# Which engine rounds h: ScalarE's second gelu in 28 of 32 slots instead of 20

### What does this kernel compute?

```python
def ffn(x, router_w, up_w, down_w):          # cut to what matters
    w = softmax(einsum('bsd,de->bse', x, router_w))
    topk_w, topk_i = top_k(w, 4); topk_w /= sum(topk_w)
    h = gelu(einsum('bsd,edh->bseh', x, up_w))           # 8 experts x 512
    y = einsum('bseh,ehd->bsed', h, down_w)
    return sum(topk_w[..., None] * take_along_axis(y, topk_i[..., None]), axis=2)

x = x + xattn(layernorm(x), ctx, ctx, Wq, Wk, Wv)        # relu on q, k, v
x = x + ffn(layernorm(x), router_w, up_w, down_w)
```

### Which lines change?

One line changes. `U` is 32, `EXP` 12, `NORM1` 9 and `NORM2` 18.

```diff
-    ACT_HI = [slot for slot in range(U) if slot % 2 == 0 and slot != EXP or slot in (NORM1, NORM1 + 2, NORM2 + 1, NORM2 + 3, NORM2 + 5)]
+    ACT_HI = [slot for slot in range(U) if slot < EXP or slot > NORM2 or slot in (EXP + 2, EXP + 4, NORM2)]
     DVE_HI = [slot for slot in range(U) if slot not in ACT_HI]
```

### What does the profiler show before the change?

The page is one execution under the profiler, slowest core; times in us unless marked ns, Lnnn a source line. Parts: engine busy times, 40 slices in busy tenths (PEclk is TensorE's granted clock), DMA queues, the critical chain, the costliest instruction groups (busy, mean ns, idle before and its releaser), DMA issues.

```text
span 1121.5 us, 18616 instructions
## 1 busy us (share of the span) xinstructions
PE 1081.7 (96%) x5995; PEld 903.5 (81%) x5995; DVE 924.4 (82%) x1857; ACT 656.4 (59%) x1063; POOL 680.6 (61%) x558
## 2 busy tenths in 40 slices
PE   5679999999999999999999999999999999999997
PEld 4668878788887878888787888878788887877866
DVE  6567898988889888898988889898888979887757
ACT  2227556565655656565565756556565655656554
POOL 4134584757558475665847566484756748475683
PEclk8889999999999999999999999999999999999999
DMA  8663524435351543526144352524545262441111
GB/s 170 134 80 62 101 53 81 93 66 104 61 110 50 85 89 72 104 54 111 48 89 89 77 104 52 100 58 86 95 76 104 49 99 64 78 81 41 38 48 48
DMA packets 130111, 89.78 MB, mean 80 GB/s; under 512 B 43680, under 2 KB 112160, under 8 KB 130016
## 3 DMA queue, kind: packets, MB, share of 16 engines
q1 hardware_dynamic: 114032, 61.45, 31.3%
q10 hardware_dynamic: 15408, 26.09, 8.8%
q0 software_dynamic: 576, 1.05, 0.6%
HBM read 46.34 MB, written 4.46 MB: 45 GB/s over the span
## 4 chain that ended last, share of the span: by engine, by line
PE 89%; DMA 3%; POOL 2%; issue 2%; DVE 2%; SPq 1%; ACT 1%; ACTq 1%; DVEq 0%; POOLq 0%
PE p_u L961 11%; PE p_y L961 10%; PE p_u L962 10%; PE p_u L963 10%; PE p_y L962 10%; PE p_y L963 10%; PE p_m L1090 9%; PE p_s L1047 5%; PE p_s L1065 5%; PE p_t L967 2%; DMA k_rows<-k_lo 1%; DMA q_rows<-q_hi 1%; PE p_t L963 1%; PE p_t L962 1%; PE p_t L961 1%
## 5 line engine op out<-in xcount | busy, mean ns | idle before, releaser
L638 ACT ACTIVATE h_full<-p_u 128x512 f32<-128x512 f32 x512 | 304.9, 598 | 358.8 <-PE p_u L963 356.3
L545 POOL TENSOR_TENSOR h_lo<-h_full,h_hi 128x512 fp32r<-128x512 f32 x256 | 339.4, 1331 | 254.7 <-DVE h_hi L923 188.8
L792 DVE TENSOR_TENSOR h_lo<-h_full,h_hi 128x512 fp32r<-128x512 f32 x256 | 217.1, 854 | 54.6 <-ACT h_hi L643 46.3
L961 PE MATMUL p_u<-x_hi,up_hi 128*128 128x512 f32 x512 | 215.0, 420 | 0.0
L961 PE MATMUL p_y<-h_hi,dn_hi 128*128 128x512 f32 x512 | 202.5, 396 | 2.2 <-POOL h_lo L545 1.8
L962 PE MATMUL p_y<-h_lo,dn_hi 128*128 128x512 f32 x512 | 202.9, 396 | 0.0
L962 PE MATMUL p_u<-x_lo,up_hi 128*128 128x512 f32 x512 | 202.9, 396 | 0.0
L963 PE MATMUL p_y<-h_hi,dn_lo 128*128 128x512 f32 x512 | 202.5, 395 | 0.0
L963 PE MATMUL p_u<-x_hi,up_lo 128*128 128x512 f32 x512 | 202.1, 395 | 0.0
L643 ACT ACTIVATE h_hi<-p_u 128x512 fp32r<-128x512 f32 x320 | 189.6, 592 | 0.0
L525 POOL TENSOR_TENSOR expert_p<-e_base,logits 128x8 f32<-128x8 f32 x60 | 114.1, 1984 | 59.9 <-DVE logits L855 59.9
(11 more groups left out here) (142 smaller groups left out, 1448.3 us busy)
## 6 DMA issues: line engine op xcount, KB each, us to landing
wb<-w_dram ACTq DMA_DIRECT2D x96, 256.0 KB, 3.8
wb<-w_dram SPq DMA_DIRECT2D x32, 256.0 KB, 3.2
k_rows<-k_hi SPq DMA_DIRECT2D x124, 64.0 KB
k_rows<-k_lo SPq DMA_DIRECT2D x124, 64.0 KB
c_in<-in_ctx_dram SPq DMA_DIRECT2D x16, 256.0 KB, 5.3
q_rows<-q_hi SPq DMA_DIRECT2D x32, 128.0 KB, 4.3
v_rows<-v_sb SPq DMA_DIRECT2D x64, 64.0 KB, 3.6
x_in<-in_x_dram SPq DMA_DIRECT2D x62, 64.0 KB, 3.5
```

The costliest lines, as they stand in the source:

```text
L545: nc.gpsimd.tensor_tensor(h_lo[:, slot % NH, :], h_full[:, slot % NH, :], f32(h_hi[:, slot % NH, :]), ALU.subtract).then_inc(h_lo_pool, 1)
L638: nc.scalar.activation(h_full[:, slot % NH, :], p_u[:, slot % 2, :], ACT.Gelu_apprx_tanh).then_inc(h_full_ready, 1)
L792: nc.vector.tensor_tensor(h_lo[:, slot % NH, :], h_full[:, slot % NH, :], f32(h_hi[:, slot % NH, :]), ALU.subtract).then_inc(h_lo_dve, 1)
L961: nc.tensor.matmul(out, lhs_hi, rhs_hi, start=start, stop=False)
```

### What were the times without the change?

| what | value |
| --- | --- |
| time, median of 3 | 1123.74 us (1121.19 to 1124.77) |
| profiled execution, its time and span | 1123.19 us, 1121.5 us |
| TensorE (PE) busy | 1081.7 us, 96% |
| VectorE (DVE) busy | 924.4 us, 82% |
| GpSimd (POOL) busy | 680.6 us, 61% |
| ScalarE (ACT) busy | 656.4 us, 59% |
| mean granted TensorE clock | 0.988 |

### What was predicted before the run?

TensorE was taken to bound the kernel. Half of 0.26 us at the scores and as little again for w_norm, counted as 0.2 us a group x 15 = 3 us of 1123.74, gave 1120.9 us, range 1116.5 to 1124.5.

### Did it help?

Run time went down by 0.58%.

The changed kernel takes 1116.4 us (median of 15 runs, 1111.83 to 1118.11); the kernel before takes 1123.12 us beside it (15 runs). The ratio is 0.9942, 95% interval 0.9932 to 0.9952: faster by 0.58%, or 6.5 us (the medians themselves differ by 6.7). The profiled execution took 1116.4 us with a span of 1114.7 us. Its mean granted clock is 0.987, against 0.988 before, so the clock is not what made it faster.

What follows compares the result with a forecast made beforehand.

Steps and rivals of the forecast that it cites:

- TensorE sets the pace and the total taken off VectorE is worth little: At 420 to 487 us TensorE is busy 66.99 of 67 us; most of 87.7 us leaves VectorE, not the limit.
- ScalarE has room for eight more gelus a group: ScalarE takes 4.7 us more a group, yet even after slot 6 with both gelus idles 0.30 us before the next h_full.
- The way to a slower kernel: ScalarE's longer turns delay k_hi and bank releases at slots 3 and 5: 0.4 us a group, 1130 us; slower 0.07.
- The waits of the scores: Two score weight loads a group wait 0.40 us each for probs; half of the matmuls' 0.26 us loss is regained.
- The share of a third: A score weight load runs ahead of its matmul, which loses only a third of the 0.40 us wait, 0.13 us.
- the point about k_hi: Before the second score load, k_lo also waits for ScalarE's k_hi, so VectorE gets on only about 0.2 us sooner.
- The wait for w_norm: At slot 2 the waits for w_norm shrink by as little again as half of 0.26 us a group.

### Why was the prediction right on the direction and short by half?

**The main cause.** The kernel became faster because the casts of slots 1, 3, 5 and 7 left VectorE, where they stood in the way of the attention scores: a steady group (one of groups 1 to 13) lost 0.42 us less to the waits for them, and the last two groups, where the same casts held up the scores and h_lo, took 2.8 us less (2.2 with these four slots alone). With these four slots alone moved the kernel took 1114.74 us, 0.9930 of before (0.9915 to 0.9945); with slots 25, 27, 29 and 31 alone it took 1123.81 us, 1.0015 (1.0002 to 1.0028). The whole change is at 0.9942 (0.9932 to 0.9952).

**How near the forecast came.** The prediction had 1120.9 us, 0.3% below the kernel before, and gave 0.61 to a change within 0.3% and 0.32 to a larger gain. The larger gain came. The ratio makes 1117.2 us of the 1123.74 us that it started from, just inside the range whose low end was 1116.5.

**TensorE sets the pace and the total taken off VectorE is worth little: right.** VectorE's busy time fell by 81.4 us and the time by 6.5. The 64 casts of the late slots, gone alone, gained nothing.

**ScalarE has room for eight more gelus a group: right.** Its busy time rose from 656.4 to 718.5 us, and no slot became longer for want of a bank: slots 3, 5, 25 to 30 kept their pitch within 0.01 us in the mean. The way to a slower kernel, a late k_hi at slot 5 or a late release of the banks, did not come about: in the group looked at k_hi (ScalarE's rounding of the keys) had waited 0.37 us for its matmuls and began right after them.

**The waits of the scores were sized too small.** The prediction took two weight loads a group that wait 0.40 us for VectorE's probs (the scores shifted by their maximum), guessed that TensorE loses a third of each, 0.13 us, and counted half of their sum, 0.13 us a group. Measured by the pitch of the slots (from the first up matmul of one to that of the next, medians over groups 2 to 13) are 0.22 us gained at slot 4, 0.08 at slot 7 and 0.12 at slot 10, together 0.42. The share of a third was the term that failed. The pitch of such a slot is 2.24 us as long as the load idles up to 0.17 us (median of slot 4 after), and beyond that it grows one for one: 2.36 us at 0.30 (slot 10 before), 2.38 at 0.32 (slot 7 after), 2.46 at 0.40 (slots 4 and 7 before). So a wait of 0.40 us cost 0.22, and slot 4 got all of it back. At slot 7 the point about k_hi held: k_lo now waits 1.01 us for it, where the cast had filled that time. Slot 10, the third load of a group, was not counted. With slot 7's cast alone moved, slot 10 took 2.24 instead of 2.36 us: the cast had stretched GpSimd's h_lo (the pair from 2.54 to 2.73 us), and that one VectorE's h_lo of slot 8 (from 0.73 to 0.93 us), which stands in front of probs.

How two such operations hold each other up is sharp in the trace of the kernel before. VectorE's h_lo takes 0.69 us alone. When it began while GpSimd's h_lo was running, it ended 0.55 to 0.56 us after the end of that one, whether the two overlapped by 0.37 us (0.93 us in all, slot 8 of a steady group) or by 1.03 (1.58 us, the same slot of group 14). The Trainium skill, SBUF — State Buffer, section "Who interferes with whom", says that a VectorE instruction with two SBUF inputs contends with a GpSimd instruction that reads SBUF, that the port pair they share is an exclusive lock, and that the order of issue decides which of them blocks. The trace agrees: in both cases GpSimd's had begun first, and only some 0.14 us of VectorE's 0.69 was done before it was over.

**The wait for w_norm went the wrong way.** The prediction added "as little again", another 0.13 us, for w_norm (its own sum, 0.26 us, it then wrote as 0.2). In fact slot 2, in which TensorE transposes w_norm, grew from 2.39 to 2.69 us, and slot 31 shrank from 1.64 to 1.47 in the median. w_norm ends 0.13 us later, counted from slot 24 (17.64 instead of 17.51 us), as it hangs on four powers on GpSimd, which taking casts off VectorE does not speed; and TensorE, sooner through slot 31, gives that back waiting and 0.12 us more. The late slots alone show the same: slot 31 0.195 us shorter, slot 2 0.301 longer. With slot 25 put back on VectorE w_norm still ended at 17.62, so most of the delay comes behind the logits: the third power begins 0.18 us sooner, but takes 2.04 instead of 1.75 us (medians). What stretches it stays open.

**The last two groups were taken for groups like the others: the largest miss.** The sum was 0.2 us times 15 groups, 3 us. Groups 1 to 13 gave 3.03 us, 0.23 each, near the forecast by luck, as errors cancel: 0.42 us gained at the scores instead of 0.13, and 0.19 lost at slots 2 and 31 in the mean instead of as much as 0.13 gained. But group 14 gave 1.15 us and group 15 with the end 1.61. Rows of the timeline of the kernel before show group 14, where VectorE's h_lo of slot 8 ran beside GpSimd's:

```profile
1016.04 1.29 POOL L545 TENSOR_TENSOR h_lo<-h_full,h_hi 128x512 fp32r<-128x512 f32 x1
1016.30 1.58 DVE L792 TENSOR_TENSOR h_lo<-h_full,h_hi 128x512 fp32r<-128x512 f32 x1 [0.71 <-ACT h_hi L643]
...
1017.80 1.21 DVE L808 TENSOR_TENSOR probs<-p_s,row_max 128x1024 f32<-128x1024 f32 x1
...
1019.07 1.11 PE L1047 MATMUL p_s<-k_rows,q_rows 128*128 128x128 f32 x8 [0.49 <-DVE probs L808]
```

Slot 10 took 3.00 us there and takes 2.24 now; with slot 7's cast alone moved it took 2.80, so the earlier casts count there too. In group 15 GpSimd waited for a late cast and TensorE for GpSimd, again in the kernel before:

```profile
1069.26 1.30 POOL L545 TENSOR_TENSOR h_lo<-h_full,h_hi 128x512 fp32r<-128x512 f32 x1 [1.06 <-DVE h_hi L923]
...
1071.95 5.20 POOL L545 TENSOR_TENSOR h_lo<-h_full,h_hi 128x512 fp32r<-128x512 f32 x4
...
1073.37 0.47 PE L961 MATMUL p_y<-h_hi,dn_hi 128*128 128x512 f32 x1 [1.00 <-POOL h_lo L545]
```

Slot 5 took 2.63 us there and takes 1.40 now; with the early slots alone moved it takes 1.39, with the late ones alone 2.62. Slot 9 fell from 2.47 to 2.00 us. In these groups TensorE has less other work, so many slots are shorter (slot 5 of group 14 took 1.58 us in the kernel before, against 2.14 in a steady group), and the same chains on VectorE and GpSimd end behind it. The slices of the page hardly show it: TensorE is busy 9 tenths in all of them but the first three and the last. The prediction took group 14 and the end for steady groups; the timeline of the kernel before, at 1016 to 1074 us, showed that they were not.

**The sum.** The groups after group 0 give 3.03 + 1.15 + 1.61 = 5.8 us of the 6.5 us measured over 15 runs; the forecast of 3 us, and with it that a change within 0.3% was likeliest, fell short by about the 2.8 us of the last two groups. The rest lies ahead of group 1, where the six traced executions differ by up to 4 us and the change's own share is not shown.

### What carries over to other kernels?

Price a move off a busy engine that is not the limit by the instructions that stand directly behind the moved ones and that the limiting engine waits for, not by busy time: four slots of eight brought all of the gain here, and the other four cost 0.1 us a group. Ask also how much of a wait is free: here the first 0.17 us of a weight load's wait cost nothing and the rest cost its full length. Price the last groups by themselves, since there the limiting engine has less to do and small waits grow. And where an operation goes away on one engine, look for what it slowed on a neighbour, and for the next chain that sets when a slot may start.

### What did the runs show that was not expected?

- Slot pitches are far sharper than times. Two kernels whose times have intervals 0.2 to 0.3% wide are told apart to 0.01 us a slot (medians over 12 groups) in one trace each.
- TensorE's busy time was 66.99 of 67 us in a stretch of the kernel before, whose groups lost 0.57 us each to waits for the scores (slots of 2.46, 2.46 and 2.36 us that take 2.24 without such a wait). The Trainium skill, Perfetto Trace Analysis, section "Identifying the Most-Contended Engine", warns that matmul busy time is no good measure of headroom; the trace agrees, since matmul records of 0.39 us start every 0.23 us and cover such gaps.
- A cast of 128x512 on VectorE takes 0.42 us alone and 1.04 to 1.37 us in slots 3 to 7 of the kernel before. Of its 192 casts 65 begin while GpSimd is at an h_lo or a sum (`acc`); they end 0.28 us after it in the median, never sooner. The 45 that begin beside a power of 128x8 take 0.42 us, as alone.
- Where GpSimd's h_lo follow each other without a pause, VectorE does not always get in between. In the last group, with the early slots alone moved, one h_lo of VectorE took 3.44 us behind three of GpSimd; with all but slot 25 moved it again took 3.44; in the changed kernel it got in and took 0.94.
- It goes the other way too: GpSimd's h_lo that follows such a cast grows with it, 2.73 us for two instead of 2.54.
